# Reordering the sums and the look-ups of TensorE, and moving four scatter chunks, in a four-layer graph network on one core

### Which function is being tuned?

```python
for l in range(2):                                   # layer 0, twice: 65 edge types
    msg = x[src]; agg = segment_sum(msg, dst * 65 + edge_type)
    out = einsum('nrd,rdk->nk', agg / maximum(cnt, 1), W[l]) + x @ root[l] + bias[l]
    h = relu(out) + relu(h @ res_W[l] + res_b[l])
# layer 1: cosine weights, summed by row
sim = dot(Wh[row], Wh[col]) / maximum(norm_row * norm_col, 1e-8)
base = adj_v * sc * (row != col)
out = scale * (coeff[0] * segment_sum((base * relu(sim))[:, None] * Wh[col], row)
             + coeff[1] * segment_sum((base * -relu(-sim))[:, None] * Wh[col], row) + coeff[2] * Wh)
# layer 2: attention, exp(leaky_relu(s_src[src] + s_dst[dst])), normalised by its row sum, elu
# layer 3: two normalised propagations h1, h2, then ((x + h1 + h2) * 0.3) @ W.T + b
```

### Which lines change?

On TensorE, step s now transposes for s+1, sums for s, and then looks up for s+1. The matmul that clears the PSUM bank is put ahead of the wait for mask and message. The cosine weight is formed by one operation less, with a new coefficient c0 - c1 made once. The 64 scatter chunks are divided anew: 20 in the first stage, 16 beside the counting pass, 2 beside the `counts` block, 2 beside the end of the first relational layer, and 24 beside the second typed table.

```diff
-EARLY_COUNT = 18
-BESIDE_COUNT = 18
+EARLY_COUNT = 20
+BESIDE_COUNT = 16
...
-    KW = {"typed": 4, "typed_again": 1, "cosine": 10, "attention": 3}.get(kind, 0)
+    KW = {"typed": 4, "typed_again": 1, "cosine": 9, "attention": 3}.get(kind, 0)
...
-                    wait_positive(pe, weighed, (s.g - 1) * KW + 1)
+                    wait_positive(pe, weighed, s.g * KW)
...
                 def sum_up(s):
                     regions = load_regions(nc, region_row, s.g, aw)
+
+                    wait_positive(pe, added, s.g - 1)
+                    for k in range(banks):
+                        pe.matmul(sums[s.slot][:, k * 512:k * 512 + per * aw], zeros[:, 0:P], zeros[:, 0:per * aw],
+                                  start=True, stop=False, skip_group_check=True)
                     pe.wait_ge(masked, s.g + 1)
                     if weighs:
                         pe.wait_ge(weighed, (s.g + 1) * KW)
                     elif kind == "plain":
                         pe.wait_ge(gathered[s.slot], (s.half + 1) * (16 * G))
-
-                    wait_positive(pe, added, s.g - 1)
-                    for k in range(banks):
-                        pe.matmul(...)
...
                 def step(s):
                     if looks and not s.last(1, NG):
                         transposes(s.next())
+                    sum_up(s)
+                    if looks and not s.last(1, NG):
                         look_up(s.next())
-                    sum_up(s)
...
-                        dve.tensor_scalar(small[:, 4, :], small[:, 3, :], 0.0, c["coeff"][:, 0:1], ALU.max, ALU.mult).then_inc(weighed, 1)
-                        dve.tensor_scalar(small[:, 5, :], small[:, 3, :], 0.0, c["coeff"][:, 1:2], ALU.min, ALU.mult).then_inc(weighed, 1)
+                        dve.tensor_scalar(small[:, 4, :], small[:, 3, :], 0.0, c["coeff"][:, 4:5], ALU.max, ALU.mult).then_inc(weighed, 1)
+                        chain(s, 6)
+                        dve.scalar_tensor_tensor(out=small[:, 5, :], in0=small[:, 3, :], scalar=c["coeff"][:, 1:2], in1=small[:, 4, :],
+                                                 op0=ALU.mult, op1=ALU.add).then_inc(weighed, 1)
                         chain(s, 7)
-                        dve.tensor_tensor(small[:, 6, :], small[:, 4, :], small[:, 5, :], ALU.add).then_inc(weighed, 1)
+                        dve.tensor_tensor(weights[0], small[:, 5, :], field(2, s.g), ALU.mult).then_inc(weighed, 1)
                         chain(s, 8)
-                        dve.tensor_tensor(weights[0], small[:, 6, :], field(2, s.g), ALU.mult).then_inc(weighed, 1)
-                        chain(s, 9)
...
+            with ExitStack() as moving:
+                stage_s, pool_s = scatter_records(nc, moving, "move_b3", rec_b, place_b.bitcast(I32), order_b,
+                                                  EARLY_COUNT + BESIDE_COUNT, 2)
+                in_a_row(nc, "counts", [
...
+            ], beside={"act": stage_s, "pool": pool_s})
...
-            relational_end(0)
+            with ExitStack() as moving:
+                stage_s, pool_s = scatter_records(nc, moving, "move_b4", rec_b, place_b.bitcast(I32), order_b,
+                                                  EARLY_COUNT + BESIDE_COUNT + 2, 2)
+                relational_end(0, beside={"act": stage_s, "pool": pool_s})
...
-                                                  EARLY_COUNT + BESIDE_COUNT, EC // SC - EARLY_COUNT - BESIDE_COUNT)
+                                                  EARLY_COUNT + BESIDE_COUNT + 4, EC // SC - EARLY_COUNT - BESIDE_COUNT - 4)
```

More of the change, by code:

```diff
@@ L120, in over_steps @@
     body(Step(1, 1, 0))
+    if count == 2:
+        return
     with eng.Fori(1, count // 2 - 1) as i:
@@ L348, in sum_up @@
                         pe.wait_ge(gathered[s.slot], (s.half + 1) * (16 * G))
-                    wait_positive(pe, added, s.g - 1)
-                    for k in range(banks):
-                        pe.matmul(sums[s.slot][:, k * 512:k * 512 + per * aw], zeros[:, 0:P], zeros[:, 0:per * aw],
-                                  start=True, stop=False, skip_group_check=True)
                     for j in range(G):
@@ L1310, in _, with in_a_row @@
                 sp.wait_ge(loaded, 16)
-def in_a_row(nc, name, ops):
+def in_a_row(nc, name, ops, beside=None):
     with ExitStack() as ctx:
@@ L1320, in in_a_row, with _ @@
         with nc.Block() as block:
+            if beside is not None:
+                @block.gpsimd
+                def _(pool):
+                    beside["pool"](pool)
             @block.vector
@@ L1330, in _ @@
             def _(act):
+                if beside is not None:
+                    beside["act"](act)
                 for k, (who, op) in enumerate(ops):
@@ L1430, in gnn_kernel @@
             ("v", lambda: v.tensor_scalar(coeff[:, 0:3], cp[:, :], coeff[:, 5:6], None, ALU.mult)),
+            ("v", lambda: v.tensor_tensor(coeff[:, 4:5], coeff[:, 0:1], coeff[:, 1:2], ALU.subtract)),
             ("v", lambda: v.tensor_scalar(coeff[:, 6:7], sc[:, :], -1.0, None, ALU.mult)),
@@ L1438, in gnn_kernel, with relational_end @@
         ])
-        def relational_end(l, x_tile=None):
+        def relational_end(l, x_tile=None, beside=None):
             BP = -(-NB // 4)
@@ L1583, in gnn_kernel @@
                           beside={"act": stage_s, "pool": pool_s})
-            in_a_row(nc, "counts", [
+            with ExitStack() as moving:
+                stage_s, pool_s = scatter_records(nc, moving, "move_b3", rec_b, place_b.bitcast(I32), order_b,
+                                                  EARLY_COUNT + BESIDE_COUNT, 2)
+                in_a_row(nc, "counts", [
                 ("v", lambda: v.tensor_reduce(inv_deg[:, :], acc3[:, :, 0:R], AX.X, ALU.add)),
@@ L1596, in gnn_kernel @@
                 ("v", lambda: v.reciprocal(tab3[:, :, 0:R], acc3[:, :, 0:R])),
-            ])
+            ], beside={"act": stage_s, "pool": pool_s})
             row_a, row_b = tiles_a[32:33, :], tiles_b[32:33, :]
```

### Where does the old version spend its time?

One profiled execution on the slowest core, in us unless ns is written; L12 is line 12 of the kernel. 1 busy time (PEld: TensorE's weight loads), 2 busy tenths in 40 slices (PEclk: granted clock), 3 DMA queues, 4 the chain that ended last, 5 costly groups with the idle time before them and its releaser, 6 DMA issues. The chain is left out here.

```text
span 18287.9 us, 187872 instructions
## 1 busy us (share of the span) xinstructions
PE 10147.7 (55%) x47041; PEld 9002.2 (49%) x47589; DVE 6305.2 (34%) x9003; ACT 2085.8 (11%) x4589; POOL 11732.4 (64%) x12590
## 2 busy tenths in 40 slices
PE   6504477777691333337777767777753333333334
PEld 3203477777541333336777757777753333333333
DVE  8888533333300222234444452222231111211111
ACT  5400011111271000001111101111110000000000
POOL 2376666666577777745666646666647777677775
PEclk9855555555695555555555555555555555555555
DMA  8600011111492111111111121111121111211111
GB/s 275 234 2 10 10 21 21 21 21 21 121 333 63 26 26 26 26 38 29 24 24 24 24 23 25 24 24 24 24 26 28 28 28 27 32 28 28 28 28 28
DMA packets 788013, 854.97 MB, mean 47 GB/s; under 512 B 329788, under 2 KB 617212, under 8 KB 787708
## 3 DMA queue, kind: packets, MB, share of 16 engines
q0 software_dynamic: 392288, 368.31, 12.5%
q1 hardware_dynamic: 395676, 486.09, 8.1%
HBM read 395.97 MB, written 457.57 MB: 47 GB/s over the span
## 5 line engine op out<-in xcount | busy, mean ns | idle before, releaser
L260 POOL DMA_INDIRECT typed_rows<-typed_table,typed_index x3520 | 3321.1, 943 | 1698.4 <-issue 1072.0
L260 POOL DMA_INDIRECT prop_rows<-node_table,prop_index x3520 | 3321.0, 943 | 1286.7 <-issue 1124.3
L361 PE MATMUL prop_sums<-prop_rows,prop_mask 128*128 128x64 f32 x7040 | 1545.8, 414 | 1549.2 <-issue 1390.6
L260 POOL DMA_INDIRECT cosine_rows<-node_table,cosine_index x1760 | 1660.2, 943 | 1130.4 <-issue 503.9
L260 POOL DMA_INDIRECT attention_rows<-node_table,attention_index x1760 | 1660.3, 943 | 1048.9 <-issue 500.6
L361 PE MATMUL typed_sums<-typed_msg,typed_mask 128*128 128x64 f32 x7040 | 1545.2, 414 | 1023.8 <-issue 713.6
L1258 POOL DMA_INDIRECT order_b<-move_b_what,move_b_at x1664 | 1614.0, 970 | 676.2 <-issue 565.5
L387 DVE TENSOR_TENSOR prop_mask<-rec_a,prop_held 128x1024 f32<-128x1024 f32 x440 | 537.2, 1221 | 3609.7 <-PE prop_sums L361 3609.6
L361 PEld LDWEIGHTS typed_sums<-typed_msg,typed_mask 128*128 128x128 f32 x7040 | 1596.1, 332 | 25.9
L361 PEld LDWEIGHTS prop_sums<-prop_rows,prop_mask 128*128 128x128 f32 x7040 | 1584.1, 330 | 11.9
L352 PEld LDWEIGHTS prop_sums<-prop_zeros 128*128 128x128 bf16 x440 | 45.8, 104 | 2954.9 <-issue 2954.9
(11 more groups left out here) (308 smaller groups left out, 16188.9 us busy)
## 6 DMA issues: line engine op xcount, KB each, us to landing
typed_table<-y_buf SPq DMA_DIRECT2D x442, 448.0 KB, 3.5
typed_table<-spare SPq DMA_DIRECT2D x440, 448.0 KB, 3.6
typed_rows<-typed_table,typed_index POOLq DMA_INDIRECT x3520, 2.4
prop_rows<-node_table,prop_index POOLq DMA_INDIRECT x3520, 2.4
cosine_rows<-node_table,cosine_index POOLq DMA_INDIRECT x1760, 2.4
attention_rows<-node_table,attention_index POOLq DMA_INDIRECT x1760, 2.4
order_b<-move_b_what,move_b_at POOLq DMA_INDIRECT x1664, 2.1
node_table<-tab SPq DMA_DIRECT2D x8, 1666.0 KB, 17.1
```

Source lines behind the costliest of these rows:

```text
L260: pool.indirect_dma_start(rows[s.slot][:, j, :], None, table, bass.IndirectOffsetOnAxis(ap=index[s.slot][:, j:j + 1], axis=0),).then_inc(g ...
L361: mm = pe.matmul(sums[s.slot][:, bass.ds(regions[j], aw)], mask[s.slot][:, j, :], what, start=False, stop=(j == G - 1), skip_group_check=True)
```

### How fast was the old version?

| what | value |
|---|---|
| median of three runs | 18297.49 us (18280.13 to 18298.12) |
| the profiled execution | 18290.12 us, its span 18287.9 us |
| busy share of the span | PE 55%, POOL 64%, DVE 34%, ACT 11% |
| granted TensorE clock in all seven edge passes | 0.50 (the lower level) |
| transposes of one step (timeline, typed pass) | 1.96 us |
| GpSimd scatter of the second order | 1664 transfers, 958 ns median, 0.30 us between two |

### Faster or slower?

The kernel now needs 6.5% less time.

The changed kernel takes 17100.37 us (median of four runs, 17096.76 to 17102.71) against 18297.09 us: a ratio of 0.9348, 95% interval 0.9332 to 0.9364. The forecast of 17300 us, 17210 to 17440, had the direction but 200 us too little of the gain. The profiled execution took 17102.71 us, with a span of 17100.1 us.

A forecast was written before the change was run, and what follows sets the result against it. The three look-up passes were taken as bound by a ring of sums, look-up and weight chain, typed then by GpSimd's gathers. Gains of 495, 180, 200 and 122 us sum to 997 us, giving 17300 us, range 17210 to 17440.

The forecast's parts named there:

- The scatter: Redivided scatter chunks: 131 and 66 us saved, blocks growing by about 19, 34 and 21 us; net gain 122 us.
- Typed: First typed pass: the step falls from 12.38 us to GpSimd's gather pace, 10.1 us, saving 495 us.
- strongest rival: Three look-up passes: stretched gathers and new issue gaps give steps of 12.4 us or more, about 18400 us; slower 0.015.
- Cosine: Cosine pass: a chain of 3.45 us stays after the look-up, giving 10.9 us a step and saving 180 us.
- a rise of the clock: TensorE's clock rising above 0.50 brings cosine and attention to the gather floor, total about 16950 us; no separate chance given.
- the gather floor: GpSimd's eight gathers a step at 943 ns, 0.30 us between them: 9.95 us; the gather-bound second typed pass shows 10.1.
- Attention: Attention pass: transposes, copy, exponential and message follow the look-up, 3.4 us; 10.85 us a step, saving 200 us.
- sum plus look-up is about 7.1 us: TensorE's two back-to-back parts of each look-up pass's step, from 3.67 and 3.51 us, taken as about 7.1 us.
- The early clearing: Typed step: transposes and clearing matmul take 2.6 us beside a weight chain of about 2.4 us; no separate gain given.
- The passes without a look-up: Gather-bound second typed pass and the propagations: claimed to gain nothing from the earlier clearing.
- The two large terms: Four scatter chunks less beside the second typed table save 131 us; two less beside the counting pass save 66 us.
- The price of the receiving blocks: Stages taking more scatter chunks: the two small blocks grow by about 19 and 34 us, the first stage by 21.

### Why was the prediction right in direction and short by 200 us?

**The main cause is the order of the sums and the look-up, as forecast.** With that alone changed the kernel takes 17448.9 us instead of 18291.5, 842.6 us of the 1197; with everything changed but that, it takes 18183.1, 108.5 us less than before. The 246 us that are left come only with both together, the order and the rest. In each step the work goes round a ring: TensorE's sums, its look-up, the weights and messages made from what was looked up, and the next sums. In the old order VectorE could make the next masks only after look-up and sums had both run (7.54 us of idle time in the typed step), and transposes, ScalarE's copy and the look-up then followed one another. In the new order VectorE idles 3.36 us there and makes the masks while TensorE looks up.

Two steps of the forecast failed, each with about 100 us or more: it left TensorE's clock at its lower level in the cosine pass, and it took sums and look-up of a step as 7.1 us long. The scatter came out 36 us worse than forecast, which hid a part of that.

**Typed, right.** The forecast was a ring of 9.9 us, just below the 9.95 us that GpSimd's eight gathers take, so 10.1 us a step and 495 us. (The 12.38 us that it gave as the old step are one step's; the mean is 12.35, which its gain goes by.) Measured: 10.08 us and 491.5 us, with the message waiting for gathered rows and GpSimd issuing without a break. The granted clock was 0.54 with the clearing early and 0.51 with it late, and the step was 10.08 and 10.07 us: here, where GpSimd bounds, the higher clock brought nothing. The gathers did not stretch beside a busier VectorE, which the forecast had as its strongest rival: 946 ns on the mean, against 943.

**Cosine, the clock.** The forecast was 10.9 us a step and 180 us, at the lower clock. It had a rise of the clock as an exception, in cosine and attention both and down to the gather floor; of these two it came in cosine alone, and in about every second step. There the sums run at a raised clock (0.93 in the stretch of sixteen that take 2.07 us, against 0.50 where they take 3.67), that step takes 9.57 us and the next 10.92, and the pass's mean is 10.27: (10.92 - 10.27) x 219 is 142 us, the size of the whole miss of 140. That is an estimate, as no run has the early clearing with the lower clock throughout. That the longer step's 10.92 us meets the forecast is luck: its sums and look-up take 6.68 us from start to start where 7.1 was counted, and what follows takes 4.24 us where 3.8 was left, of which the forecast named 3.45.

Ahead of the raised sums TensorE had looked up, transposed and cleared the bank in one unbroken run and then idled 1.7 us; ahead of the sums at the lower clock it did the same and idled 1.6 us, so this alone does not tell the two apart. With the clearing put back behind the message, the idle time is longer (2.2 to 2.4 us), the granted clock is 0.51 instead of 0.58 and the step 11.19 us: this run, in which nothing else was changed, shows that the raise hangs on the early clearing. With the new order alone, its clearing late, the clock is 0.51 too. The Trainium skill, "TensorE: Matmul & The Clock Gate", section "What's actually happening", says that the gate has two states, 1.2 and 2.4 GHz, and that activity releases the lower one, which is the default. The two speeds of the same sixteen sums in cosine agree with the first. The second does not by itself tell these passes apart: TensorE was busy for 2012 of 2270 us in attention, granted 0.50, and for 1860 of 2240 us in cosine, granted 0.58. Why cosine rises and attention does not, no run here shows.

**Attention, a term mis-sized.** The forecast was 10.85 us a step: 7.1 for sums and look-up, the rest for what follows. The measured step is 10.38 us, at a clock of 0.50, so the clock is not the cause. From start to start the sums take 3.37 us, the look-up 3.27, and transposes to the next sums 3.71. The failed step is "sum plus look-up is about 7.1 us": the lengths of merged runs in the trace before, 3.67 and 3.51 us, make about that, but the last matmul's end overlaps the next run, and 6.64 us is the time from start to start. That is 0.46 us of the 0.47, about 100 us in the pass. The parts that the forecast named do not add up to its step either: 7.1 and 3.4 us make 10.5, and 0.35 us stand in the 10.85 without a name (0.35 in cosine, 0.2 in typed). What follows the look-up measured 3.71 us, so that unnamed rest was needed.

**The early clearing, counted as hidden.** The forecast put it beside the weight chain and gave it no price. Hidden it is: put back on the ring it costs attention 0.20 us a step, 44 us. In cosine it costs 0.92 us, by the estimate from the longer step 0.65 of it through the clock. Together with the new order it is worth 231 us in this kernel; without that order the passes hardly feel it (old steps but for 0.09 us in attention). The passes without a look-up gained nothing, as forecast (+3.9 and +7.4 us).

**The cosine operation, nearly nothing.** Its chain is 0.12 us shorter (0.86 against 0.98 us in one step of each trace). With the old weight put back in the changed kernel the cosine step stays at 10.27 us.

**The scatter, right in sign, 36 us short.** Forecast -122, measured -86.1. The two large terms held (-129.7 against -131, -60.2 against -66). The price of the receiving blocks was too low: +32.1, +22.5 and +49.3 where 21, 19 and 34 were counted. A block ends only some time after its last transfer: 6.8 us from the end of the last scatter instruction (4401.0 us) to the next block (4407.8 us) at the end of the relational layer. In the two small blocks the forecast had room for that: it made each 72 us long (53 + 19 and 38 + 34), 6.5 more than their 52 transfers. In the first stage it had too little: there the last transfer ends at 1421.3 us and the next gather starts at 1437.4. Before, GpSimd waited 51.9 us at that place, so two chunks of 65.5 us push it back by 13.6, and a forecast of 21 leaves 7.4 us for this wait, which took 16.2. What the small blocks lacked is that the transfers ran slower beside VectorE, as the timeline of the relational block shows:

```profile
4326.92 0.96 POOL L1261 DMA_INDIRECT order_b<-move_b_what,move_b_at  x1 [0.30 <-issue]
4327.85 3.49 DVE L1493 TENSOR_TENSOR part<-part,biases 128x3200 f32<-128x3200 f32 x1 [7.58 <-DMA part<-typed_table]
4328.19 3.99 POOL L1261 DMA_INDIRECT order_b<-move_b_what,move_b_at  x1 [0.30 <-issue]
4331.38 1.83 DVE L1496 TENSOR_TENSOR part<-part,acc 128x1600 f32<-128x1600 f32 x1
4332.48 1.56 POOL L1261 DMA_INDIRECT order_b<-move_b_what,move_b_at  x1 [0.30 <-issue]
```

A transfer that takes 0.96 us alone takes 3.99 beside one VectorE operation. Twelve slowed transfers in this block (1.42 to 3.99 us) add 13.7 us, most of the 15 by which it missed; one in the `counts` block (3.80 us) adds 2.8 of the 3.5 there. The Trainium skill, "SBUF — State Buffer", section "SBUF: two separate sides", says that a VectorE operation with two SBUF inputs and a GpSimd operation that reads SBUF share a port pair, which the first of them holds for its whole instruction. The trace agrees in that the operation has two SBUF inputs and the transfer ends 0.84 us after it; that the port pair is the cause, no run here isolates. In the `counts` block the VectorE operation has one SBUF input, and the transfer ends 0.83 us after it:

```profile
2017.38 3.67 DVE L1616 TENSOR_SCALAR acc<-acc 128x6370 f32<-128x6370 f32 x1
2018.08 3.80 POOL L1261 DMA_INDIRECT order_b<-move_b_what,move_b_at  x1 [0.30 <-issue]
2021.08 39.97 DVE L1617 RECIPROCAL tab<-acc 128x6370 f32<-128x6370 f32 x1
2022.18 0.96 POOL L1261 DMA_INDIRECT order_b<-move_b_what,move_b_at  x1 [0.30 <-issue]
```

The transfers beside the reciprocal, which has one SBUF input too, keep their 0.96 us.

### What carries over to other kernels?

Where a pass's step is a ring through several engines, put the work that the next step waits for first on the shared engine, so that the other engines' part of the next step runs beside what is left; here that was worth 843 us with no instruction added. Move what needs no data of the step, such as a bank clear, ahead of the wait, and read the granted clock again afterwards. Size a ring from start to start, not by the lengths of merged runs, and when work is moved into a small block, count the time after its last transfer and look at what VectorE does beside it.

### What did the runs show of the hardware that was not expected?

- The granted clock can alternate with the kernel's own steps: in the cosine pass sixteen sums took about 2.1 and 3.67 us nearly in turn, and moving one 0.63 us clearing matmul behind a wait took the pass's mean clock from 0.58 to 0.51.
- In that alternation a chain longer by 0.12 us did not lengthen the mean step (10.27 us with either cosine weight); with the clearing late, at a clock of 0.51, the two forms differed by 0.11 us.
- A GpSimd-issued scatter of 0.96 us took 3.99 us beside a VectorE tensor_tensor of 3.49 us on two SBUF tensors, and 3.80 us beside a tensor_scalar of 3.67 us with one; beside a reciprocal of 39.97 us the scatters kept 0.96 us.
